# Turning the normalised x2 one head step later in three batches of four

**Trace summary.** How to read it: one execution, slowest core, us unless ns; L and a number is a source line. 1 busy time by engine, 2 the same in 40 slices (tenths; PEclk the granted TensorE clock), 3 DMA queues, 4 the chain that set the end, 5 groups by cost and what they waited for, 6 DMA issues and landing times. The chain is left out here.

```text
span 2189.7 us, 41236 instructions
## 1 busy us (share of the span) xinstructions
PE 1858.6 (85%) x13886; PEld 1336.9 (61%) x13886; DVE 1240.8 (57%) x2533; ACT 965.2 (44%) x3104; POOL 157.7 (7%) x204
## 2 busy tenths in 40 slices
PE   5999999999999999999999999957666666657663
PEld 4788888888888888888888888732111111112132
DVE  5688788878887878778878887641000000000043
ACT  3666666666666666666666666631000000000000
POOL 1001010010010011001101001010000000000000
PEclk8999999999999999999999999978878788788765
DMA  5656656565666556656565656759999999999999
GB/s 158 152 141 159 145 143 156 147 159 132 151 153 157 132 146 156 154 128 160 151 149 135 159 146 150 229 217 383 422 422 422 422 422 422 422 422 422 422 351 386
DMA packets 130332, 520.33 MB, mean 238 GB/s; under 512 B 25694, under 2 KB 25694, under 8 KB 95039
## 3 DMA queue, kind: packets, MB, share of 16 engines
q1 hardware_dynamic: 109318, 460.68, 65.3%
q0 software_dynamic: 12112, 40.38, 5.5%
q10 hardware_dynamic: 8704, 16.78, 2.0%
HBM read 344.99 MB, written 38.40 MB: 175 GB/s over the span
## 5 line engine op out<-in xcount | busy, mean ns | idle before, releaser
L462 ACT ACTIVATE pr<-S,negmax 128x256 f32<-128x256 f32 x1024 | 477.6, 473 | 461.5 <-DVE negmax L637 419.1
L637 DVE TENSOR_REDUCE negmax<-S 128x2 f32<-128x512 f32 x512 | 351.3, 686 | 153.9 <-PE S L771 147.4
L1063 PE MATMUL OP<-ring,hT 128*32 128x512 f32 x1024 | 179.3, 864 | 158.2 <-DMA ring<-L_ffn_w_in 155.1
L781 PE MATMUL TP<-ident,pr 128*128 128x128 f32 x2048 | 308.0, 273 | 1.0 <-ACT pr L462 0.8
L781 PEld LDWEIGHTS TP<-ident,pr 128*128 128x128 f32 x2048 | 237.0, 140 | 2.0 <-ACT pr L462 1.1
L771 PE MATMUL S<-k_stack,q_stack 128*128 128x256 f32 x1024 | 211.4, 288 | 11.8 <-DMA k_stack<-qk 5.7
L988 ACT ACTIVATE o<-FP 32x512 f32<-32x512 f32 x32 | 18.8, 588 | 455.5 <-PE FP L1070 455.5
L1018 DVE COPY part<-OP 128x512 f32<-128x512 f32 x32 | 22.1, 692 | 346.4 <-PE OP L1066 346.4
L732 PE MATMUL A<-xT,w_q 128*128 128x256 f32 x1536 | 216.9, 291 | 1.5 <-DVE xT L590 1.5
L732 PE MATMUL A<-cT,w_k 128*128 128x256 f32 x1536 | 215.7, 290 | 2.8 <-DVE cT L590 2.8
L741 PE MATMUL A<-w_o,oT 128*128 128x512 f32 x768 | 209.5, 408 | 1.3 <-DVE oT L628 0.6
(11 more groups left out here) (130 smaller groups left out, 2294.5 us busy)
## 6 DMA issues: line engine op xcount, KB each, us to landing
ring<-L_ffn_w_in SPq DMA_DIRECT2D x256, 1024.0 KB, 26.3
q_stack<-qk SPq DMA_DIRECT2D x512, 128.0 KB, 2.3
k_stack<-qk SPq DMA_DIRECT2D x512, 128.0 KB, 2.4
xt<-x_in SPq DMA_DIRECT2D x32, 512.0 KB, 3.7
ct<-ctx_in SPq DMA_DIRECT2D x32, 512.0 KB, 3.8
x<-x_in POOLq DMA_DIRECT2D x32, 512.0 KB, 5.0
x_scratch<-x POOLq DMA_DIRECT2D x32, 512.0 KB, 3.0
xr<-x_scratch SPq DMA_DIRECT2D x16, 1024.0 KB, 37.2
```

Of the source, the lines that this page charges most:

```text
L462: last = nc.scalar.activation(pr[:, s % 2, q, :], S[s % 2][:, T * q:T * q + T], ACT.Exp, bias=negmax[:, s % 2, q:q + 1], accum_out=den[:, ...
L637: nc.vector.reduce_max(negmax[:, s % 2, :], S[s % 2][:, :].rearrange("p (q t) -> p q t", q=TT), axis=AX.X, negate=True).then_inc(maxed, 1)
L781: last = turn(TP[hh % 2][:, T * kt + P * qt:T * kt + P * qt + P], pr[:, hh % 2, qt, P * kt:P * kt + P], ident[:])
L1063: last = mm(OP[n][B * c:B * c + B, :], hT[:, n, s, B * c:B * c + B], ring[:, PER * n + KC + c, D * s:D * s + D], start=(s == 0), stop=(s = ...
```

**Old kernel.**

| | before |
|---|---|
| median of 3 runs | 2188.5 us (2186.89 to 2189.22) |
| the profiled execution's own time | 2191.32 us |
| its span | 2189.7 us |
| PE busy | 1858.6 us (85%) |
| DVE busy | 1240.8 us (57%) |
| ACT busy | 965.2 us (44%) |
| PE busy from 60 to 1450 us | 1361.23 of 1390.00 us |
| PE busy from 1480 to 2189 us | 451.93 of 709.00 us, DMA share 1.01 |

**Reference program.**

```python
x = x + tanh(g_xattn[0]) * xattn(layernorm(x), ctx, ctx, Wq, bq, Wk, bk, Wv, bv, Wo, bo)
# ffn:
logits = einsum('bsd,ed->bse', layernorm(x), gate_w) + gate_b
probs = softmax(logits, axis=-2)
vals, idx = top_k(probs, 8)              # for each expert, over the tokens of a batch
merged = einsum('bked,bke->bed', tok, vals)
h = gelu(concat([merged, ones]) @ w1)
o = concat([h, ones]) @ w2
out = zeros_like(x).at[idx].add(o * vals)
x = x + tanh(g_ffn[0]) * out
```

**Patch.** In the batches with k other than 0, the turn of the first half of x2 moves from the end of PE's step 13 to the end of step 14, and that of the second half from step 14, ahead of the projection, to step 15, ahead of the projection. ACT's two copies move from its steps 13 and 14 to 14 and 15. For k = 0 the order stays.

```diff
@@ scalar
-                    if s in (13, 14) and fin:
-                        i = s - 13
+                    if s in ((13, 14) if k == 0 else (14, 15)) and fin:
+                        i = s - (13 if k == 0 else 14)
                         after(act, lg_mm, g if k else g - 1)
                         after(act, x2T_mm, 2 * (b - 1) + i + 1)
@@ tensor
                 q = (k - 1) % GB
+                second = 14 if k == 0 else 15
                 for s in range(H):
...
-                    if s == 14 and fin:
+                    if s == second and fin:
                         after(pe, x2T_out, 2 * (b - 1) + 1)
                         turn_tiles(x2[:, q, :, :], 1, x2T_mm)
...
-                    if s == 13 and fin:
+                    if s == second - 1 and fin:
                         after(pe, n2_out, 2 * b)
```

**Forecast.** TensorE (PE) was taken to set the pace in the attention stage. A loss of 0.6 us a batch over 24 batches, 14 us, less 4 us absorbed, gave 2188.5 + 10 = 2198.5 us; predicted 2198 us, range 2188 to 2205.

**Effect.** Change in run time: +1.1%.

| | before | after |
|---|---|---|
| median | 2187.69 us (2184.63 to 2189.22, 4 runs) | 2212.38 us (2210.72 to 2213.42, 4 runs) |
| ratio, 95% interval | | 1.0114 (1.0101 to 1.0126) |
| profiled execution, own time | 2191.32 us | 2211.76 us |
| its span | 2189.7 us | 2210.2 us |

The account below looks back on a forecast made before the run.

Parts of the forecast that it names:

- The wait for the norm comes back at once: PE at step 14's output product: the 14.5 us norm wait returns behind DVE's pT copy; gain only 0.06 us a batch.
- Two turns left behind the output product instead of one, 0.35 us net: PE behind step 14's output product: two x2 turns left, not one, 0.41 us each; net 0.35 us slower.
- The wait for ScalarE's copy between the turns, 0.25 us: Bank M between the turns: turn plus copy need 1.26 us, PE fills about 1.0; 0.25 us more a batch.
- A part, say 4 us, falls into waits that PE has anyway at the next batch's start: PE at the next batch's start: existing waits absorb about 4 us of the 14 us loss over 24 batches.
- The prediction's way to a faster kernel, 2178 us,: DVE at the pT copy: holds PE less, DVE catches up, most of 14.5 us kept; 2178 us, faster given 0.12.

**Why the prediction was wrong: the direction and the first cause were right, the loop's end was missing.**

The kernel became slower by 1.14% (1.0101 to 1.0126), 24.7 us, where 9.5 us more and a range up to 2205 us were forecast. The main cause: nothing is gained ahead of the output product of step 14, which stands 1.3 us behind the norm in both kernels, and time is lost behind it. In the traces each changed batch loses 0.73 us there, mostly by the second turn and the wait for the copy between the turns (16.7 us over 23 batches), and PE's loop branch, taken up later, costs another 7.5 us at the loop's end. The forecast had the first part, somewhat too small, and in place of the second a gain of 4 us.

**The wait for the norm comes back at once: right.** The prediction said that PE, rid of the turn, would stand at the output product of step 14, because the copy of head 11's probabilities to pT follows the norm in DVE's order, and that only 0.06 us a batch would be gained. Measured, from the norm's end to the output product: 1.32 us before, 1.31 after. From the first scores of step 12 to that product the 23 changed batches ahead of the last together took 1.0 us more, not 0.06 us less each. PE's 14.5 us of waits for the norm became 23.3 us in front of that product, 24 times, as PE has one turn of 0.41 us less to do before it; 1.28 us in the batch looked at. With the norm applied behind the copy in the changed batches, the kernel took 2192.8 us against 2189.6, and the ratio to the kernel before fell from 1.0114 to 1.0017, and that wait to 5.7 us: DVE's order is what kept the hoped gain away. It is not what made the loss, as the kernel before has the same order; the time behind the product and the longer stalls at the loop's end, below, were still there in that kernel (2.3 to 2.9 us each).

**Two turns left behind the output product instead of one, 0.35 us net: right.** The two take 0.36 and 0.41 us of PE in the batch looked at. With the second turn alone moved, so that one turn stands behind the product as before, the stretch from the product to the next batch grew by only 0.04 to 0.07 us (medians with k = 1 and 2).

**The wait for ScalarE's copy between the turns, 0.25 us: right, and slightly larger.** The weight load of the second turn waited 0.32 us for it. Together the stretch from the output product to the next batch grew from 4.94 to 5.72 us, 0.78 us, where 0.66 was reckoned for it (0.41 and 0.25). Over the batches with k = 1 and 2 the two traces differ by 0.75 us a batch (12.0 us over 16), against the 0.6 forecast. With these sixteen changed alone the kernel took 2198.5 us against 2189.6, ratio 1.0041 (1.0027 to 1.0056).

**"A part, say 4 us, falls into waits that PE has anyway at the next batch's start": this step failed, and with the other sign.** This term was put in without a row for it. The gap at the start of the group's first batch looked like a wait for a transfer of keys (the profile wrote 0.50 us to it in one place). At the four places where the loop over groups goes round it is mostly the loop branch of PE's sequencer, which takes 3.4 to 4.4 us and is hidden by the matmuls that are queued behind its start. Before, the last matmul started 3.10 us behind it and the gaps were 0.4 to 1.2 us; with the change the sequencer stood at the wait for the first copy of x2 until 1.50 us ahead of the last matmul's start, and the gaps were 2.3 to 2.7 us. That is 7.5 us more (2.8 to 10.3), in place of 4 us less. Shown apart: in the kernel before, one more wait ahead of step 15's last projection with k = 3, which the array hardly feels, made it 0.48% slower (0.32% to 0.65%; 2198.1 us against 2186.9) and the four gaps 10.2 us. The second turn moved alone, with its wait fulfilled when the sequencer came to it, made no difference (0.9999; 0.9990 to 1.0009), with 4.8 us in the four gaps. And with k = 3 left as before the loss fell from 1.14% to 0.41%; that run takes away the loop's end and what these batches lose behind the output product together.

**The sum.** In the traces the batches with k = 1 and 2 add 12.0 us, those with k = 3 ahead of the last batch 13.3 us, of which 7.5 are the loop's end and 5.8 the seven batches themselves (0.83 each, much as with k = 1 and 2). Those with k = 0 add 0.2, and the last batch, in which PE has no projections for a next one, is 3.5 us shorter; there the change gained (among other things, 2.44 us of waiting for the norm became 0.85 us at the output product). As the first batch also starts 0.6 us earlier, this makes 21.3 us by the last scores, for 20.5 us of span. The medians differ by 4.2 us more, which is how far the two executions traced lie from their medians; one trace of each can't place it further.

**The prediction's way to a faster kernel, 2178 us,** needed DVE to catch up ahead of the copy to pT. It can't in this order: the norm, a maximum and the copy follow each other without a gap (starts at 663.12, 664.03, 664.63 in the kernel after).

**What to carry to other kernels.**

When a wait is moved to a later place, look up what else the late engine owes between the old place and the new: if another product of it is needed there first, nothing is gained, and the order on the late engine is what to change. Give a bank that is used twice at least the time of both its uses between them. And where a hardware loop goes round, look at the last wait ahead of the branch that is not yet fulfilled when the engine's sequencer comes to it: its time up to the loop's end has to hide the branch, even if the engine's array never waits for it.

**What the runs showed of the hardware that was not expected.**

- The loop branch of PE's sequencer took 3.42 to 4.39 us at the 24 places where the loop went round in the six traces, and 0.08 us where the loop was left. One packet of 16,384 bytes on an instruction queue starts behind each branch's start, and the branch ended 1.2 to 1.6 us behind that packet's end all 24 times; as a rule, the later the packet ended, the longer the branch. DVE's and ACT's branches of the same loop took 0.05 to 0.07 us; a trip round it has some 3050 recorded instructions on PE, 481 on DVE and 610 on ACT. That the fetching makes PE's branch long is thus likely, and no run shows it apart. The Trainium skill gives about 108 ns for a compare-and-branch ("Advanced Engine Details and Errata", section "Control Flow Timing"); PE's branch that isn't taken is near that, and so in size are those of DVE and ACT; the taken ones of PE's batch loop are not.
- The sequencer runs ahead of the array by up to 3.1 us of matmuls over waits that are fulfilled, and stands at one that isn't: the branch was taken up 0.16 us (the kernel before with one wait more) and 0.19 to 0.21 us (the change) behind the end of the ScalarE copy waited for.
- The profile can name a plausible transfer for such a gap: at the same place it wrote 0.50 us to the keys before and 2.63 us to nothing after.
